# ScalarE squares the centred sum and copies the turned probabilities ahead of the norms of queries and keys

**Profiler page.** One profiled execution on the slowest core, in us unless ns is written; L12 is line 12 of the kernel. 1 busy time (PEld: TensorE's weight loads), 2 busy tenths in 40 slices (PEclk: granted clock), 3 DMA queues, 4 the chain that ended last, 5 costly groups with the idle time before them and its releaser, 6 DMA issues. The chain is left out here.

```text
span 571.7 us, 10924 instructions; the slowest of 8 cores (565.1 to 571.7 us)
## 1 busy us (share of the span) xinstructions
PE 456.5 (80%) x4295; PEld 291.1 (51%) x4295; DVE 396.9 (69%) x602; ACT 336.7 (59%) x542; POOL 176.7 (31%) x130
## 2 busy tenths in 40 slices
PE   4488999999999986261089999999876998888875
PEld 1266777767776764110033333333244676666763
DVE  1687889889789756672069888894028688758863
ACT  4356858777787664200045767667745476756863
POOL 2167856666656203400000000000003665144500
PEclk9699999999999998676579999999967799998999
DMA  7610010001100000311100000000001010011000
GB/s 219 207 38 20 22 38 10 19 22 33 25 19 21 11 2 0 128 65 80 78 8 2 1 2 1 1 1 1 1 2 37 19 30 19 1 27 32 15 2 18
DMA packets 8320, 18.28 MB, mean 32 GB/s; under 512 B 1310, under 2 KB 2974, under 8 KB 8054
## 3 DMA queue, kind: packets, MB, share of 16 engines
q1 hardware_dynamic: 8270, 17.58, 10.6%
HBM read 9.66 MB, written 1.61 MB: 20 GB/s over the span
## 5 line engine op out<-in xcount | busy, mean ns | idle before, releaser
L1629 ACT ACTIVATE att_probs<-psum 128x512 f32<-128x512 f32 (+1 forms) x128 | 83.1, 702 | 90.7 <-PE psum L1581 90.6
L1647 DVE TENSOR_REDUCE att_neg_half<-psum 128x1 f32<-128x512 f32 x160 | 102.5, 687 | 44.4 <-PE psum L1563 43.4
L677 POOL TENSOR_TENSOR f_h_low<-xs,f_h_high 64x256 fp32r<-64x256 f32 x16 | 11.2, 701 | 212.0 <-ACT f_h_high L937 211.4
L1581 PE MATMUL psum<-Q,K 128*128 128x256 bf16 (+1 forms) x256 | 47.4, 305 | 29.1 <-DMA Q<-att_m_rows 28.5
L695 POOL TENSOR_TENSOR f_rot<-f_rot 128x1024 f32<-128x1024 f32 x24 | 57.0, 2376 | 35.4 <-DVE f_rot L1084 34.8
L1563 PE MATMUL psum<-K,Q 128*128 128x512 bf16 x160 | 56.1, 410 | 14.7 <-DMA Q<-q_parts 12.8
L705 POOL TENSOR_TENSOR f_rot<-f_rot,f_rnorm 128x512 f32<-128x512 f32 x48 | 51.2, 1088 | 25.1 <-ACT f_rnorm L965 23.3
L687 POOL TENSOR_TENSOR f_rot<-f_rot,f_inverse 128x1024 f32<-128x1024 f32 x21 | 39.8, 1897 | 39.6 <-DVE f_inverse L1115 39.6
L1581 PEld LDWEIGHTS psum<-Q,K 128*128 128x128 bf16 x256 | 22.5, 99 | 53.3 <-issue 30.8
L1591 PE MATMUL psum<-att_probs,vq 128*9 128x256 f32 (+1 forms) x512 | 46.9, 438 | 0.5 <-ACT att_probs L1629 0.5
L724 PE MATMUL psum<-wqkv_high,f_h_high 128*128 128x512 f32 x68 | 33.7, 495 | 7.5 <-DVE f_rot L1084 4.7
(11 more groups left out here) (161 smaller groups left out, 1106.7 us busy)
## 6 DMA issues: line engine op xcount, KB each, us to landing
f_v_mix<-f_v_cur SPq DMA_DIRECT2D x48, 128.0 KB, 2.3
K<-k_parts SPq DMA_DIRECT2D x3, 576.0 KB
late_base<-in_rot SPq DMA_DIRECT2D x1, 1024.0 KB, 10.6
su_wqkv<-in_wqkv SPq DMA_DIRECT2D x1, 768.0 KB, 7.6
late_wqkv<-in_wqkv SPq DMA_DIRECT2D x1, 768.0 KB, 15.8
k_parts<-prj_parts_k SPq DMA_DIRECT2D x3, 256.0 KB, 2.1
late_w<-in_w SPq DMA_DIRECT2D x1, 684.0 KB, 12.0
Q<-q_parts SPq DMA_DIRECT2D x1, 648.0 KB
```

The costliest lines, as they stand in the source:

```text
L1581: last = nc.tensor.matmul(e_slot(e)[:, h % 2, 0:columns(qc)], K[:, head(j, h), kt * P:(kt + 1) * P], Q[qc][:, head(j, h), :], start=True, ...
L1629: nc.scalar.activation(probs[:, g % 2, 2 * e:2 * e + 2, 0:columns(qc)], e_slot(e)[:, :, 0:columns(qc)], ACT.Exp, scale=float(DH) ** -0.5). ...
L1647: last = nc.vector.tensor_reduce(neg_half[:, j, row, kc:kc + 1], bank[:, :], AX.X, ALU.max, negate=True)
```

**Starting point.**

| what | us |
|---|---|
| median of 3 runs | 571.48 (571.24 to 571.88) |
| the profiled execution's own time | 573.52 |
| its span on the slowest core | 571.7 |
| busy: TensorE | 456.5 (80%) |
| busy: VectorE | 396.9 (69%) |
| busy: ScalarE | 336.7 (59%) |
| busy: GpSimd | 176.7 (31%) |

**Computes.**

```python
x = x + 0.5 * ffn(layernorm(x))          # x: 4 x 1024 x 128; ffn: two layers
x = x + attention(layernorm(x))          # 16 heads of 8
x = x + 0.5 * ffn(layernorm(x))

# one layer of ffn: 8 heads of 64, windows of 64 tokens
q, k, v = split(shift_token(x) @ wqkv)
q, k = rotary_xpos(l2norm(q) * qs, l2norm(k) * ksc)
x = x + local_attention(q, k, v) @ wo
h = shift_token(x)
h = (h - mean(h)) / sqrt(var(h) + 1e-05) * lg + lb
a, g = split(h @ w1 + b1)
x = x + (a * gelu(g)) @ w2 + b2
```

**Modification.** In a step with a closing group (`first`) and a tile x, ScalarE's call of `norms(x)` stood ahead of `square_centred(first)` and `evict_probs(d)`. It now stands behind both, where it stood before in the steps without a closing group. Steps whose norms come early (`norms_first`) and steps without a tile x keep their order.

```diff
                 if first:
-                    if x and not norms_first(step):
-                        norms(x)
                     square_centred(first)
                 if early_norm and first is plan.groups[-1]:
                     early_norm.norm.scalar_square(act, 1)
...
                 if second:
                     gelu(second, 2)
                     nc.scalar.preload_act_table_set("natural_log_exp_and_others")
-                if x and not first and not norms_first(step):
+                if x and not norms_first(step):
                     norms(x)
                 if first:
                     deviation(first)
```

**After the run.** Slower: a run takes 1.2% more time than it did.

The changed kernel takes 578.46 us (median of 4 runs, 577.25 to 579.43); the kernel before took 571.36 us in the same comparison (4 runs). The ratio is 1.0116 with a 95% interval of 1.0091 to 1.0140: slower, by about 7 us. The forecast was slower by 2.3 us, with 575.5 as the upper bound. Times are medians of the runs in which no group of cores ran slow at a lower clock.

A forecast was written before the change was run, and what follows sets the result against it. The prediction took ScalarE to bound the worked step from the sums of squares on. Five groups at 0.39 us (1.95) plus 0.3 for four others gave 571.48 + 2.25 = 573.7 us, range 572.1 to 575.5.

The forecast's parts named there:

- ScalarE loses about 0.4 us ahead of the deviation: In the worked FFN step, the copy waits for turned blocks until 154.35, so the logarithm starts at 156.05, 0.39 us later.
- the step that the prediction worked out: One touched FFN step, sums of squares arriving at 153.70 after ScalarE idled 3.07 us; ScalarE was said to bound it thereafter.
- Five of nine groups pass this on: In five touched groups VectorE waits for the exponential, so the delay passes on: 5 x 0.39 = 1.95 us.
- the other four have slack and pass on 0.3 us together: In four touched groups, weight work on VectorE gives slack, so they pass on perhaps 0.3 us together.
- The turned queries and keys still come before ScalarE can copy them: GpSimd's product with the norms moves from 155.12 to about 156.1, yet turning finishes before late ScalarE; no cost added.
- the way to a faster kernel: Variance about 1 us sooner; if TensorE sets the steps, five gain 0.4 us each, giving 569.5 us; chance of faster 0.08.

**Why the direction was right and the size wrong.**

The kernel became 7 us slower (571.4 to 578.5). The main cause of the measured outcome is the copy of the turned probabilities ahead of the norms of queries and keys. In the nine steps of the pipeline that the change touches, six in the first FFN phase and three in the second, it waits some 0.5 us for TensorE with ScalarE idle, where the norms used to fill the wait, and it pushes the norms back by 1.6 us. With the square alone moved forward, and the copy left behind the norms, the first phase's stretch (ScalarE's squares of step 3 to those of step 15) took 131.8 us; with the copy forward too it took 135.2 (132.3 before). The mean span of the eight cores was 568.0 us with the square alone forward, 572.7 with both and 567.9 before.

**ScalarE loses about 0.4 us ahead of the deviation (the logarithm and exponential that release VectorE's first product of a group): right.** In the step that the prediction worked out, the logarithm came 0.43 us later (forecast 0.39), and VectorE's first product of the group waited 0.42 us longer. That step and the one behind it grew by 0.40 us together. The norms came 1.60 us later; the prediction wrote some 1.7, though its own figures give 155.25 - 153.70 = 1.55.

**Five of nine groups pass this on, the other four have slack and pass on 0.3 us together: this step failed.** The four with weight work on VectorE (steps 4, 6, 8 and 10 of the first phase) lengthened their pairs of steps by 0.82, 1.06, 0.15 and 0.35 us, 2.38 in all and not 0.3, while the two without it lost 0.40 and (only up to the squares of step 15) 0.11. The sum is the stretch's 2.90. The slack itself is there in part: in the kernel before with ScalarE held up by two extra copies, some 0.40 us per step, and the norms on time, steps 6 and 8 passed on 0.22 and 0.01 us. But step 10 passed on 0.42, weight work or not, and step 4 passed on 1.16, as the delay pushed a subtraction of VectorE into a GpSimd instruction. And in step 6 the change cost 1.06 us, 0.84 more than the lost time alone: that part came by the path of the next paragraph.

**The turned queries and keys still come before ScalarE can copy them, so the late norms cost nothing: wrong in step 6.** In step 6 GpSimd's product with the norms takes 3.07 us, not 2.04, as VectorE builds tables at the same time; it took 3.03 there before the change too. TensorE stops twice for it, 0.88 and 0.60 us, and ScalarE then waits 0.73 us, on all eight cores. In the other steps ScalarE did not come to wait; in the one that the prediction worked out TensorE was done 0.2 us before the copy. In step 4 the late product runs on under VectorE's subtraction, which took 0.92 us in place of 0.43. With the norms moved back once more, by 1.0 us, behind the deviation, the stretch grew by another 3.2 us although VectorE then waited less for the deviation. So the late norms are a path of their own, which the prediction saw and put at nothing. An estimate of its share of the 2.90 us is 1.3: the 0.84 of step 6 and the 0.49 by which the subtraction of step 4 grew, if that passes on whole. The 1.6 left are about what the two extra copies cost without the 0.99 that their own collision added to the subtraction (2.62 - 0.99). No run put in the late norms without lost time on ScalarE, so the division is not shown.

**The second phase: the sum was 1.2 us for three steps, and its parts were different.** Step 3 and the one behind it lost 0.5 and 0.4 us where the clock was full. Step 7 gained 1.1 us: there TensorE had waited 0.84 us for the square, and no longer did (timeline, before and then after):

```profile
504.71 0.70 PE L844 MATMUL psum<-f_hn,mean_ones 128*128 128x256 f32 x2 [0.84 <-ACT f_hn L998]
```

```profile
507.66 0.59 PE L844 MATMUL psum<-f_hn,mean_ones 128*128 128x256 f32 x2
```

This is the mechanism that the prediction named as the way to a faster kernel, an earlier variance, at work in one step of nine. Step 9 lost more than its 0.4: 53.2 us passed from it to the end where 51.6 had on the mean of the cores. TensorE was granted 0.85 or 0.86 of its clock in the last 12.5 us on all eight cores, where four had 0.93 or more before. With step 9 alone put back, six cores had 0.92 or 0.93 again and the mean core lay 3.6 us above the kernel before instead of 4.8. Over the eight kernels profiled, 22 of 24 cores had 0.81 to 0.86 in the last stretch where the copy ran ahead of the norms in step 9, and 24 of 40 had 0.92 or more where it ran behind them. That the order in step 9 bears on the clock of the end is likely by this, and not shown, as each kernel was profiled once. The clock of the end was in no term of the sum.

**What stays open.** The mean core grew by 4.8 us (567.9 to 572.7). The new order in the first phase alone gave 2.7 of it and in the second alone 1.2; 0.9 is assigned to neither. Of the rest of the 7 us, 1.1 lies in the slowest core: it lay 3.9 us above the mean in the four runs of the change and 2.8 in those of before, and in the experiments between 2.4 and 4.4. The kernel before itself moved between 571.4 and 572.7 us from one comparison to another. No run here separates that from chance.

**What to carry to other kernels.**

Before an instruction is moved forward in an in-order queue, look up when its own input lands: if that is later than its new place, what stood there before was filling a wait, and all behind it is now late by the gap. Price the instruction that was overtaken down its whole chain over the other engines, in each step with its own durations, and not in one sample step. A step where one engine has spare time need not be a step with slack: check every queue that the delay enters.

**What the runs showed of the hardware.**

```profile
67.22 0.43 DVE L1141 TENSOR_TENSOR f_hn_low<-f_hn,f_hn_high 128x256 fp32r<-128x256 f32 x1
67.26 1.54 POOL L319 TENSOR_TENSOR wqkv_low<-late_wqkv,wqkv_high 128x512 fp32r<-128x512 f32 x1
```

```profile
65.73 2.32 POOL L705 TENSOR_TENSOR f_rot<-f_rot,f_rnorm 128x512 f32<-128x512 f32 x2 [1.35 <-ACT f_rnorm L965]
...
67.42 0.92 DVE L1139 TENSOR_TENSOR f_hn_low<-f_hn,f_hn_high 128x256 fp32r<-128x256 f32 x1
```

```profile
66.56 1.27 POOL L319 TENSOR_TENSOR wqkv_low<-late_wqkv,wqkv_high 128x512 fp32r<-128x512 f32 x1
66.69 1.42 DVE L1144 TENSOR_TENSOR f_hn_low<-f_hn,f_hn_high 128x256 fp32r<-128x256 f32 x1
```

The same subtraction takes 0.43, 0.92 and 1.42 us. The two long ones end 0.29 and 0.28 us after GpSimd's instruction does (65.73 + 2.32 = 68.05 against 68.34; 67.83 against 68.11), as if most of it had only run from there, and the three durations are the same within 0.01 us on all eight cores. Where VectorE came first, by 0.04 us, it took its usual time, and GpSimd's instruction took 1.54 us where it took 1.27 ahead of VectorE's. The Trainium skill says in SBUF — State Buffer, section "Who interferes with whom", that a VectorE instruction with two SBUF inputs contends with a GpSimd instruction that reads SBUF, and that issue order decides who blocks. These rows agree.

The granted clock of the kernel's last 11 to 13 us, with 28 or 30 matmuls, was 0.73 to 0.74, 0.81 to 0.86, 0.92 to 0.93 or 1.00 on the mean of the stretch (1.00 is 2.4 GHz throughout, a lower value means that part of it ran at 1.2), and the stretch then lasted about 13.1, 11.9 to 12.9, 10.9 to 11.1, or 10.9 to 11.5 us. In the 30 us before it the clock was 1.00 on every core, with TensorE busy for 24.0 us after the change and 24.5 before. The value changed between kernels that differ by fractions of a microsecond, and not only by what changed just ahead of the end: with the new order in the first phase alone, some 350 us earlier, seven of eight cores had 0.93 and one 1.00, where the kernel before had four cores at 0.86 or less. What brings which value is not settled here.
